# Sampling in sets of 36 samples, three samples by nine taps to a row group, with two thirds of the spread weights made on GpSimd

### What does this kernel compute?

```python
q = conv1x1(gn(x), Wq, bq)                     # B=4, C=128, 56x56; two groups of 64 channels
o = gelu(bn(dwconv(dwconv(dwconv(q)))))        # three 3x3 convolutions of stride 2: 7x7 = 49 windows
o = conv1x1(o, off_w)                          # 2 x 784 offsets for each of 49 windows, per group
off = tanh(o) * (1/H, 1/W) * 2.0
sg = off + grid                                # 784 grid points (28x28), moved by under one pixel
samp = bilinear(gn(x), sg)                     # 4 neighbours: floor, floor+1, zero outside
k = conv1x1(samp, Wk, bk); v = conv1x1(samp, Wv, bv)
# window attention: 49 windows of 64 queries over 784 samples, bias table, 8 heads; then Wp
x = x + that
# then on the tokens: LayerNorm, 8-head attention over 3136, top-2 of 8 experts
```

### What does the change do?

Samples are handled in 22 sets of 36 (the last one partly empty): 4 row groups of 32 partitions, each with 9 taps x 3 samples = 27 used rows, and 3 such "shots" to a set. One row group needs a spread of only 3 columns for each weight, and its product has 27 rows, 64 channels and 147 columns; the four row groups write four PSUM banks, in two halves. The offset weights are loaded once, without the nine copies: the offsets of 36 samples are made on 36 partitions, go through Tanh, and a product with a selection matrix brings them to the 128 rows of taps. Rows outside the image are put to zero by the mask. From set 4 on POOL makes two of a set's three spreads; VectorE makes the rest and takes two of the four copies out of PSUM, ScalarE the other two. Stores: five of 144 samples and one of 64. The features by group are written by ScalarE in `prepare`.

```diff
-SC = 14
-KP = TAPS * SC
-CHUNKS = NS // SC
-STORES = 8
+SC, SHOTS, TILES = 3, 3, 4
+SET = SC * SHOTS * TILES
+SETS = -(-NS // SET)
+PER = 4
+STORE = PER * SET
+FULL = NS // STORE
+LEFT_OVER = NS - FULL * STORE
+STORES = FULL + 1
...
+        RING, CONSTS = 3, 4
+        POOL_FROM = 4
+        HALVES = 2
+        coef = m.sb("coef", [C, RING, SHOTS, GROUPS, NW])
+        shift = m.sb("shift", [C, 2, 2, SHOTS * QW])
+        spread = m.sb("spread", [C, RING, SHOTS, GROUPS, NW, SC])
+        out_sb = m.sb("samples_sb", [C, 2, NW, STORE])
...
+        def spread_shot(eng, q, k, done):
+            if q >= RING:
+                eng.wait_ge(half_mm, HALVES * (q - RING + 1))
+            eng.wait_ge(coef_ok, q + 1)
+            shape = [C, QW, SC]
+            weights = coef[:, q % RING, k].rearrange("p g w -> p (g w)").unsqueeze(2).to_broadcast(shape)
+            mask = front.mask[:, q, k].unsqueeze(1).to_broadcast(shape)
+            eng.tensor_tensor(spread[:, q % RING, k].rearrange("p g w s -> p (g w) s"), weights, mask, ALU.mult).then_inc(done, 1)
+
+        def move_out(eng, copy, q, r, done):
+            u, k = divmod(q, PER)
+            eng.wait_ge(half_mm, HALVES * q + r // 2 + 1)
+            if k == 0 and u >= 2:
+                eng.wait_ge(stored[u % 2], DMA * (u // 2))
+            first = SET * k + SHOTS * SC * r
+            out = out_sb[:, u % 2, :, first:first + SHOTS * SC].rearrange("p w (k s) -> p w k s", k=SHOTS)
+            copy(out, sps[r][:, 0:SHOTS * NW * SC].rearrange("p (k w s) -> p w k s", w=NW, s=SC)).then_inc(done, 1)
...
 POOL:
+                for q in range(POOL_FROM, SETS):
+                    for k in range(1, SHOTS):
+                        spread_shot(pool, q, k, spread_pool)
...
 TensorE:
+                def select(q):
+                    pe.wait_ge(tanh_done, q + 1)
+                    if q:
+                        pe.wait_ge(abs_done, 2 * q)
+                    for k in range(SHOTS):
+                        last = pe.matmul(wide[:, k, 0:2 * QW], front.select[:, k], tanhs[:, q % 2], start=True, stop=True)
+                    last.then_inc(select_mm, 1)
+
+                def sums(q, half):
...
+                    if q:
+                        pe.wait_ge(act_out, 2 * q - 1 + half)
+                        pe.wait_ge(dve_out, 2 * q - 1 + half)
+                    for k in range(SHOTS):
                         for g in range(GROUPS):
+                            for r in (2 * half, 2 * half + 1):
+                                rows = slice(32 * r, 32 * r + TAPS * SC)
+                                last = pe.matmul(sps[r][GC * g:GC * g + GC, NW * SC * k:NW * SC * k + NW * SC],
+                                                 front.patch[rows, q, k, GC * g:GC * g + GC],
+                                                 spread[rows, q % RING, k, g].rearrange("p w s -> p (w s)"), start=True, stop=True)
+                    last.then_inc(half_mm, 1)
...
+                for q in range(SETS):
+                    sums(q, 0)
+                    if q + 2 < SETS:
+                        select(q + 2)
+                    sums(q, 1)
+                    if q + 4 < SETS:
+                        offsets(q + 4)
...
 ScalarE:
+                for q in range(SETS):
+                    copy_out(q, 0)
+                    if q + 2 < SETS:
+                        moves(q + 2)
+                    copy_out(q, 2)
+                    if q + 3 < SETS:
+                        tanh(q + 3)
...
 VectorE:
+                for q in range(SETS):
+                    if q + 1 < SETS:
+                        spread_of(q + 1, 0)
+                    copy_out(q, 1)
+                    if q + 1 < SETS:
+                        spread_of(q + 1, 1)
+                        spread_of(q + 1, 2)
+                    copy_out(q, 3)
+                    if q + 2 < SETS:
+                        weights(q + 2)
...
 windows, loads of a window's samples:
-                    sp.dma_start(samp[:, n % RING].rearrange("c (u s) -> c u s", u=STORES),
+                    sp.dma_start(samp[:, n % RING, 0:FULL * STORE].rearrange("c (u s) -> c u s", u=FULL),
                                  d["samples"][:, :, n].rearrange("u c s -> c u s")).then_inc(samp_in[n % RING], DMA)
+                    sp.dma_start(samp[:, n % RING, FULL * STORE:], d["samples_end"][:, n]).then_inc(samp_in[n % RING], DMA)
```

More of the change, by code:

```diff
@@ L303, in _ @@
                 act.wait_ge(conv_mm, 3)
-                act.activation(front.features[:], gps[:, 0:NW], ACT.Gelu, bias=small[:, 2:3],
-                               scale=small[:, 3:4]).then_inc(feat_ready, 1)
+                act.wait_ge(features_zeroed, 1)
+                for g in range(GROUPS):
+                    rows = slice(GC * g, GC * g + GC)
+                    act.activation(front.by_group[rows, g], gps[rows, 0:NW], ACT.Gelu, bias=small[rows, 2:3],
+                                   scale=small[rows, 3:4]).then_inc(feat_ready, 1)
             @block.tensor
@@ L361, in __init__, with piece_of @@
         self.patch_in = [sems(f"patch_in{i}") for i in range(self.PIECES)]
-        self.offw_in = [sems(f"off_w_in{i}") for i in range(self.RING)]
     def piece(self, i):
[L365 to L369, removed]
+        return slice(self.FIRST_SETS[i], self.FIRST_SETS[i + 1])
+    def piece_of(self, q):
+        return sum(first <= q for first in self.FIRST_SETS) - 1
     def load(self, sp, d):
-        for dst, src in ((self.mask, "own_sample"), (self.tap_offsets, "tap_offsets"), (self.inside, "tap_inside")):
+        for dst, src in ((self.mask, "own_sample"), (self.tap_offsets, "tap_offsets"), (self.offw, "off_w_t"),
+                         (self.select, "select_sample")):
             sp.dma_start(dst[:], d[src]).then_inc(self.consts_in, DMA)
-        for q in range(self.RING):
-            self.load_offw(sp, d, q)
         for i in range(self.PIECES):
@@ L388, in sample @@
         m = Memory(nc, stack)
-        QUAD, QUADS = front.QUAD, front.QUADS
         QW = GROUPS * NW
[L391 to L404, removed]
+        RING, CONSTS = 3, 4
[5 more added lines that the diff above has]
+        out_sb = m.sb("samples_sb", [C, 2, NW, STORE])
+        tanhs = m.sb("offset_tanh", [SET, 2, 2 * QW])
+        ops = [m.ps(f"off_ps{u}", [SET, 512]) for u in range(2)]
+        wide = m.ps("off_of_taps_ps", [C, 4, 256])
+        sps = [m.ps(f"samples_ps{r}", [C, 512]) for r in range(TILES)]
+        off_mm, tanh_done, select_mm, abs_done = sems("off_mm"), sems("tanh_done"), sems("select_mm"), sems("abs_done")
         hat_done, coef_ok = sems("hat_done"), sems("coef_ok")
@@ L407, in sample, with by_pool, by_dve @@
         spread_dve, spread_pool = sems("spread_dve"), sems("spread_pool")
-        chunk_mm, chunk_out = sems("chunk_mm"), sems("chunk_out")
+        half_mm, act_out, dve_out = sems("half_mm"), sems("samples_out_act"), sems("samples_out_dve")
         stored = [sems(f"samples_stored{u}") for u in range(2)]
[L411 to L424, removed]
+        def by_pool(q):
+            return 2 * max(q + 1 - POOL_FROM, 0)
+        def by_dve(q):
+            return SHOTS * (q + 1) - by_pool(q)
+        def spread_shot(eng, q, k, done):
[14 more added lines that the diff above has]
+            copy(out, sps[r][:, 0:SHOTS * NW * SC].rearrange("p (k w s) -> p w k s", w=NW, s=SC)).then_inc(done, 1)
         with nc.Block() as block:
@@ L428, in _ @@
             def _(sp):
[L429 to L441, removed]
-                for u in range(STORES):
-                    if ((u + 1) * PER - 1) // QUAD >= QUADS - 3:
-                        store(u)
+                for u in range(STORES):
+                    sets = min(PER * (u + 1), SETS)
+                    sp.wait_ge(act_out, 2 * sets)
+                    sp.wait_ge(dve_out, 2 * sets)
+                    if u < FULL:
+                        sp.dma_start(d["samples"][u], out_sb[:, u % 2]).then_inc(stored[u % 2], DMA)
+                    else:
+                        sp.dma_start(d["samples_end"], out_sb[:, u % 2, :, 0:LEFT_OVER]).then_inc(stored[u % 2], DMA)
                 for u in range(2):
@@ L453, in centre @@
                     pool.wait_ge(front.patch_in[i], DMA)
-                    chunks = front.patch[:, front.piece(i)]
-                    pool.tensor_tensor(chunks, chunks, front.mean_rows[:].unsqueeze(1).to_broadcast([KP, CHUNKS // front.PIECES, C]),
+                    patches = front.patch[:, front.piece(i)].rearrange("p q k c -> p (q k) c")
+                    count = SHOTS * (front.FIRST_SETS[i + 1] - front.FIRST_SETS[i])
+                    pool.tensor_tensor(patches, patches, front.mean_rows[:].unsqueeze(1).to_broadcast([C, count, C]),
                                        ALU.subtract).then_inc(patch_ok, 1)
-                pool.wait_ge(front.consts_in, 3 * DMA)
+                pool.wait_ge(front.consts_in, CONSTS * DMA)
                 for i in range(front.PIECES):
                     centre(i)
```

(110 more changed lines are left out.)

42 lines of the change are left out of this document (24 added, 18 removed).

### Where does the old version spend its time?

How to read it: one execution, slowest core, us unless ns; L and a number is a source line. 1 busy time by engine, 2 the same in 40 slices (tenths; PEclk the granted TensorE clock), 3 DMA queues, 4 the chain that set the end, 5 groups by cost and what they waited for, 6 DMA issues and landing times. The chain is left out here.

```text
span 1418.0 us, 26359 instructions; the slowest of 8 cores (1411.1 to 1418.0 us)
## 1 busy us (share of the span) xinstructions
PE 1287.7 (91%) x10082; PEld 694.1 (49%) x10082; DVE 1037.1 (73%) x1883; ACT 869.6 (61%) x1396; POOL 264.9 (19%) x263
## 2 busy tenths in 40 slices
PE   4599819999999999999977989999999999989999
PEld 2445306777777777777744123333333333323444
DVE  5699936777777777777734979889898798823763
ACT  3499916676666666666635036666666666677552
POOL 4734323223232222323112300000000000000000
PEclk9799969999999999999979569999999999999999
DMA  9777579686868687776305300000000000001000
GB/s 201 267 197 232 175 197 217 157 184 152 177 151 185 154 180 160 172 168 140 84 14 157 108 1 1 7 7 1 6 1 7 4 15 18 0 7 29 7 6 12
DMA packets 122155, 140.20 MB, mean 99 GB/s; under 512 B 61571, under 2 KB 117515, under 8 KB 120619
## 3 DMA queue, kind: packets, MB, share of 16 engines
q1 hardware_dynamic: 121166, 137.76, 39.8%
q10 hardware_dynamic: 864, 0.77, 0.2%
HBM read 47.77 MB, written 24.49 MB: 51 GB/s over the span
## 5 line engine op out<-in xcount | busy, mean ns | idle before, releaser
L1602 DVE TENSOR_REDUCE maxima_of_parts<-max_ps 128x1 f32<-128x448 f32 x686 | 383.9, 616 | 53.0 <-PE max_ps L1460 46.0
L1658 ACT ACTIVATE weights<-s_ps 128x768 f32<-128x768 f32 (+1 forms) x400 | 308.7, 823 | 147.5 <-PE s_ps L1475 147.0
L938 DVE CUSTOM_DVE_ANT_1 minus_logits<-logits_ps,bias_table 128x784 f32<-128x784 f32 x196 | 189.9, 970 | 78.3 <-PE logits_ps L816 78.3
L1047 ACT ACTIVATE probs<-minus_logits,minus_max 128x784 f32<-128x784 f32 x196 | 185.6, 947 | 87.8 <-DVE minus_max L938 87.8
L1460 PE MATMUL max_ps<-k_stack,q_stack 96*128 96x448 bf16 (+1 forms) x728 | 237.4, 379 | 1.7 <-DVE maxima_of_parts L1602 1.6
L1475 PE MATMUL s_ps<-q_stack,k_stack 99*128 99x384 bf16 (+1 forms) x800 | 197.8, 334 | 6.7 <-ACT weights L1658 5.9
L1488 PE MATMUL sums_ps<-weights,values 128*32 128x384 f32 (+1 forms) x1600 | 175.2, 509 | 0.7 <-ACT weights L1658 0.3
L697 DVE COPY probs_turned<-turned_ps 128x512 f32<-128x512 f32 x196 | 135.2, 690 | 49.2 <-PE turned_ps L840 49.2
L840 PE MATMUL turned_ps<-identity_w,probs 128*128 128x128 f32 x1176 | 163.6, 275 | 1.3 <-ACT probs L1047 0.9
L1460 PEld LDWEIGHTS max_ps<-k_stack,q_stack 96*128 96x128 bf16 (+1 forms) x728 | 66.9, 97 | 169.2 <-DVE maxima_of_parts L1602 131.4
L840 PEld LDWEIGHTS turned_ps<-identity_w,probs 128*128 128x128 f32 x1176 | 133.6, 141 | 32.3 <-issue 23.7
(11 more groups left out here) (220 smaller groups left out, 1489.3 us busy)
## 6 DMA issues: line engine op xcount, KB each, us to landing
k_window_stack<-k_window_parts SPq DMA_DIRECT2D x294, 196.0 KB, 4.9
scratch_samples<-samples_sb SPq DMA_DIRECT2D x8, 2401.0 KB, 11.3
samp<-scratch_samples SPq DMA_DIRECT2D x49, 392.0 KB, 4.2
off_w_taps<-in_off_w_taps SPq DMA_DIRECT2D x14, 504.0 KB, 10.7
bias_table<-in_bias_table SPq DMA_DIRECT2D x1, 5408.0 KB, 43.9
q_window_stack<-scratch_qw_parts SPq DMA_DIRECT2D x42, 112.0 KB, 4.5
k_stack<-w SPq DMA_DIRECT2D x42, 112.0 KB, 2.3
patch<-in_patches SPq DMA_DIRECT2D x4, 882.0 KB
```

What stands on the lines that cost most here:

```text
L938: dve.tensor_tensor_reduce(out=logit[:, g].rearrange("p (h r c) -> p h r c", h=2, c=RS), in0=wide_bank("logits", n, g)[:, :, 0:HS].rearran ...
L1047: act.activation(prob[:, n % 2, g], logit[:, g], ACT.Exp, bias=least[:, n % 2, g:g + 1], scale=-1.0, accum_out=den[:, n % END, g:g + 1]).t ...
L1602: dve.tensor_reduce(most[:, half, i, kc:kc + 1], bank[:, 0:ROWT], AX.X, ALU.max).then_inc(max_out, 1)
L1658: act.activation(prob[:, k % RING, :, 0:width], sps[s % 2][:, :, 0:width], ACT.Exp, scale=float(HC ** -0.5)).then_inc(weights_ok, 1)
```

### How fast was the old version?

| | |
|---|---|
| time before, median of 3 | 1420.77 us (1419.55 to 1422.05) |
| time of the profiled execution | 1419.93 us |
| its span, slowest core (range of the 8 cores) | 1418.0 us (1411.1 to 1418.0) |
| PE / DVE / ACT / POOL busy | 1287.7 (91%) / 1037.1 (73%) / 869.6 (61%) / 264.9 (19%) us |
| mean granted TensorE clock of the cores | 0.949 to 0.954 |
| DMA, whole span | 140.20 MB, mean 99 GB/s |

### Faster or slower?

Run time went up by 1.4%.

The changed kernel takes 1441.81 us (median; 1421.41 us for the kernel before beside it). The ratio is 1.0144, with a 95% interval of 1.0124 to 1.0164: 20 us slower, where 17 us faster had been forecast. One of its four executions ran in a slower state (1520.83 us, with four cores at a mean granted clock of 0.84) and is left out of the ratio. In the profiled execution the spans of the cores lie between 1433.9 and 1439.9 us, and the mean granted TensorE clock is 0.903 to 0.906, where it was 0.949 to 0.954.

A forecast was written before the change was run, and what follows sets the result against it. TensorE was to bound sampling at 22 x 4.2 = 92 us where 113 us were, -20 us; a tail longer by 2 to 3 us made the sum -17 us, so 1403 us, range 1389 to 1417.

The forecast's parts named there:

- TensorE needs 4.2 us a set: In sampling: TensorE takes 4.2 us per set of 36 samples, 22 x 4.2 = 92 us where 113 us were.
- the way to the other side: In sampling: row groups run one after the other, sums 79 us and more, TensorE 118 us, about 1428 us; slower had 0.12.
- TensorE becomes the bound: In sampling: TensorE, at 4.2 us a set, sets the pace in place of VectorE; that is -20 us.
- The overlap of row groups: In the sums of sampling: row groups overlap in part, so the sums cost 50 to 65 us, up to 79.1 otherwise.
- The added selection: In sampling on TensorE: the new selection products add about 24 us.
- The offsets: In sampling on TensorE: offset products fall from 224 records to 88, from 30.2 to 12 us.
- VectorE and ScalarE: In sampling, per set: VectorE 3.4 us; ScalarE 2.0 us for two copies of 441 elements and 1.2 for the rest.
- POOL's share of the spreads: In sampling: POOL makes 36 of 66 spread pieces, and VectorE loses about 0.9 us a set to POOL.
- The tail: End of sampling: a 3.6 MB store still runs when the last of 1.6 MB is issued, adding 2 to 3 us.

### Why was the prediction wrong?

**Main cause.** TensorE, made the pacing engine of sampling by the change, runs there at the lower of its two clock levels: granted clock 0.50 (1.2 GHz) from 48 us to the end of the stage, where it had been 1.00 (2.4 GHz) for nearly all of the stage from 68 us on. At that clock a set of 36 samples takes 6.41 us; at the full clock, with a burst of full products put directly before the first sums, the first set took 3.51 us. The sums and copies of the stage took 133 us (22 sets, of which the last few do no work for later ones) where they took 114 us before; 22 sets at 3.51 us would be 77 us, an estimate from one set. A second run supports it: with four full products added to each set, a core at the full clock needed 5.59 us a set, 3.47 us without those four. So by this estimate the change would have been a gain at the old clock; it is a loss of 20 us (1441.81 against 1421.41 us) at the new one.

**What holds the clock down is the sums' use of 27 rows of the array instead of 126.** With the old layout unchanged but for its sums and offsets contracting over 27 rows, the clock stayed at 0.50 throughout the stage and the kernel took 1480.3 instead of 1422.8 us. With the new layout unchanged but for its sums contracting over 128 rows, the clock was back at 1.00 from 76 us on and the kernel took 1414.3 us, 27.5 us less than the changed kernel though a half of its sums occupies the array for 3.26 instead of 1.75 us at the same clock. A low start is not the reason: with a burst of full products directly before the first sums, the first set ran at 1.00, the clock fell as that set ended, with TensorE never idle, and the second set took 6.41 us. In the Trainium skill, "TensorE: Matmul & The Clock Gate", section "What's actually happening", the array's clock is halved by default and sustained activity of TensorE releases it. The two levels agree with the trace; but in it TensorE is busy for 60.00 of 60 us at 0.50, so here a busy engine alone did not release it, and the measurement decides.

**The step that failed** is the price of TensorE's work: "TensorE needs 4.2 us a set" was worked out from durations that the old layout had at the full clock, and it took for granted that products of 27 rows would be given that clock. A set took 6.41 us, at a granted clock of 0.50. The prediction had no term for the clock, nor a rival with it; the way to the other side that it named, row groups one after the other, led to 1428 us and not to the 1441.8 us measured, and is not what happened.

**That TensorE becomes the bound** was right: both copying engines wait for the sums, 71.0 and 62.6 us.

**The overlap of row groups** was taken as partial, with 50 to 65 us for the sums. It was better than that: at the full clock a half of the sums took 0.98 us, 44 times that is 43 us. That row groups run one after the other is refuted: at 0.50 a half took 1.75 us with two row groups side by side and 3.26 us without. The Trainium skill, "TensorEngine Tiling (Array Packing)", "Theoretical Speedup", promises a larger factor for a contraction this short, up to four; only two row groups follow each other in a half here, and the factor measured is 1.9.

**The added selection** was forecast at 24 us and would be 22 x 1.26 = 28 us at the full clock; it was 51.1 us at the lower one. The offsets, forecast at 12 us, would be 22 x 0.53 = 12 us at the full clock and were 17.9 us. The added selection was not too much work in itself: with it in place the kernel with full-row sums was faster than the kernel before.

**VectorE and ScalarE** were put at 3.4 and 3.2 us a set. In the 60 us behind 100 us (60/6.41 = 9.36 sets) they were busy for 25.85 and 22.72 us, 2.8 and 2.4 us a set; a copy of 441 elements took 0.67 us, not 1.0. That they got lighter was right, and worth nothing behind a slower TensorE.

**POOL's share of the spreads** was expected to cost VectorE 0.9 us a set. It cost next to nothing: a set's operations of VectorE last 0.46 + 0.47 + 0.47 + 2 x 0.68 = 2.8 us, all of its busy time, and its spread took 0.47 us beside one of POOL as without it. With all spreads on VectorE the kernel took 1443.2 us, no different, as TensorE sets the pace.

**The tail** was forecast to grow by 2 to 3 us; the last store stood alone for 12.0 us instead of 10.5, 1.4 us more.

**The start** was left out of the sum and cost 4.4 us. POOL subtracts the mean rows from 48.8 to 67.7 us in the changed kernel, and VectorE's operations beside it are drawn out: one product of 294 elements took 5.18 us, as long as one of POOL's, which takes 0.47 us when POOL is idle, and the first sums came at 68.9 us. The Trainium skill, "SBUF — State Buffer", "SBUF: two separate sides", describes such an exclusive lock, held for a whole instruction, for VectorE operations with two SBUF inputs against POOL's. The product agrees with it. That no run moved POOL's subtraction leaves the 4.4 us argued, not shown.

What stays open: how many rows are needed, and whether rows that meet zero weights count. With the selection over 128 rows and the offsets made for 128 samples, about half of TensorE's time, the clock stayed at 0.50 in the sums (1448.0 us), though it reached 1.00 ahead of them, where only these products ran; four full products added to each set raised it at 79 us on one core and near 236 us on another.

### What carries over to other kernels?

Before pricing TensorE work that is to be packed into small row groups, look at the granted clock of the stage and ask whether the new products will be granted it: here two row groups side by side nearly halved the array time of the sums, and the halved clock took that back and nearly doubled the time of every other product in the stage. When the engine that sets the pace is relieved and TensorE becomes the bound, the clock turns from a side matter into the price of the stage. A stage in which TensorE is busy for all of the time and the clock reads 0.50 is the sign to look for.

### What did the runs show of the hardware that was not expected?

- TensorE busy without a gap for 120 us (68.9 to 190 us), with the clock at 0.50 all through; with the rows of the sums raised from 27 to 128, 1.00 from 76 us on.
- The clock fell from 1.00 to 0.50 between 81 and 82 us with no idle time of TensorE, 3 us after products of 128 rows gave way to the row-grouped mix.
- One mix of products for which the eight cores of a chip rose from 0.50 to 1.00 at different times, 79 us on one and near 236 us on another, with spans from 1426.9 to 1500.9 us.
- A VectorE operation of 0.47 us lasted 5.18 us beside one of POOL.
